# Expert weights in half-size transfers, spread over the masks and the first gathers

## What was changed

Each expert's weights are brought by two transfers of 128 x 640 instead of one of 128 x 1280. The sixteen pieces go out in order: one after each of the eleven masks, then one after each of the first five gathers. Experts 0 to 4 and the first half of expert 5 so start during the attention, the rest during the experts. `gate` waits for both halves.

```diff
 EXPERT_WIDTH = 2 * INNER + IT * HALF
+WEIGHT_PIECES = 2
+PIECE = EXPERT_WIDTH // WEIGHT_PIECES
...
-            for e in range(E):
-                sp.wait_ge(masked, e + 1)
-                sp.dma_start(weights[:, e, :], expert_w[e]).then_inc(in_expert[e], 16)
+            def load_piece(n):
+
+                e, part = divmod(n, WEIGHT_PIECES)
+                columns = slice(part * PIECE, (part + 1) * PIECE)
+                sp.dma_start(weights[:, e, columns], expert_w[e][:, columns]).then_inc(in_expert[e], 16)
+
+            for n in range(N_UNITS):
+                sp.wait_ge(masked, n + 1)
+                load_piece(n)
+            for n in range(N_UNITS, E * WEIGHT_PIECES):
+                sp.wait_ge(gathered, n - N_UNITS + 1)
+                load_piece(n)
             sp.wait_ge(result_ready, 1)
...
             def gate(e):
-                pe.wait_ge(in_expert[e], 16)
+                pe.wait_ge(in_expert[e], 16 * WEIGHT_PIECES)
```

## The computation

```python
h = _layernorm(x) * (1 + ca) + sa
x = x + ga * attention(h, Wq, Wk, Wv, Wo)        # causal, 16 heads of 8, rotary positions
h = _layernorm(x) * (1 + cb) + sb
x = x + gb * experts(h, gate_w, w_gate, w_up, w_down)

# experts: each of 8 experts takes the k = 128 tokens of highest affinity
affinity = softmax(h @ gate_w.T)
gating, idx = top_k(affinity.T, k)
x_in = h[idx]
y = (silu(x_in @ w_gate.T) * (x_in @ w_up.T)) @ w_down.T
out[idx] += gating * y
```

## The kernel as it stood

| what | before |
|---|---|
| time, median of 3 runs | 117.55 us (117.0 to 117.73) |
| profiled execution, span of its slowest core (core 1) | 115.8 us |
| spans of the eight cores | 113.0 to 115.8 us |
| TensorE (PE) busy | 101.3 us, 88% |
| VectorE (DVE) busy | 77.0 us, 66% |
| ScalarE (ACT) busy | 53.4 us, 46% |
| GpSimd (POOL) busy | 35.6 us, 31% |
| chain that ended last | PE 77%, DVE 13%, issue 6% |
| expert weights: eight issues, median time to landing | 4.5 us (4.3 to 7.9) |
| issues of the expert weights | 25.2 to 52.0 us |
| first read of the weights | 76.4 us |

### Its profile

One profiled execution on the slowest core, in us unless ns is written; L12 is line 12 of the kernel. 1 busy time (PEld: TensorE's weight loads), 2 busy tenths in 40 slices (PEclk: granted clock), 3 DMA queues, 4 the chain that ended last, 5 costly groups with the idle time before them and its releaser, 6 DMA issues.

```text
span 115.8 us, 3974 instructions; the slowest of 8 cores (113.0 to 115.8 us)
## 1 busy us (share of the span) xinstructions
PE 101.3 (88%) x1600; PEld 81.4 (70%) x1600; DVE 77.0 (66%) x267; ACT 53.4 (46%) x122; POOL 35.6 (31%) x90
## 2 busy tenths in 40 slices
PE   0389999999999999999939765799999999999980
PEld 0348688877867757688727342599899899999960
DVE  4945589977878788723210489806897887978431
ACT  4451753465436516889750515453332532334410
POOL 6140279144061240662340036400303123033210
PEclk9999999999999999999995997559999999999999
DMA  1982000006422764068700000000000000000001
GB/s 44 214 238 95 0 6 0 3 6 225 127 107 55 216 230 189 3 189 203 294 7 6 0 0 0 0 0 6 0 8 0 0 6 0 0 6 0 6 3 45
DMA packets 2610, 7.34 MB, mean 63 GB/s; under 512 B 416, under 2 KB 928, under 8 KB 2592
## 3 DMA queue, kind: packets, MB, share of 16 engines
q1 hardware_dynamic: 2448, 7.07, 20.1%
q10 hardware_dynamic: 144, 0.01, 0.1%
HBM read 6.95 MB, written 0.13 MB: 61 GB/s over the span
## 4 chain that ended last, share of the span: by engine, by line
PE 77%; DVE 13%; issue 6%; ACT 1%; POOL 1%; DVEq 0%; ACTq 0%
PE bank L700 10%; PE bank L718 10%; PE bank L777 9%; PE bank L1007 7%; PE bank L1019 7%; PE bank L977 5%; PE bank L680 4%; PE bank L1033 3%; PE bank L704 3%; PE bank L1049 3%; DVE beats L1240 2%; DVE beats L1315 2%; PE bank L938 2%; PE bank L755 2%; DVE maxima L1167 2%
## 5 line engine op out<-in xcount | busy, mean ns | idle before, releaser
L1167 DVE TENSOR_REDUCE maxima<-bank 128x1 f32<-128x384 f32 (+3 forms) x44 | 25.4, 635 | 5.9 <-PE bank L704 5.9
L516 ACT ACTIVATE probs<-bank 128x512 f32<-128x512 f32 (+1 forms) x44 | 21.3, 563 | 11.5 <-PE bank L718 11.5
L389 POOL TENSOR_SCALAR_AFFINE_SELECT probs<-probs 128x512 f32<-128x512 f32 x15 | 9.3, 635 | 19.9 <-ACT probs L516 19.3
L777 PE MATMUL bank<-probs,v_sb 128*32 128x128 f32 x320 | 12.5, 297 | 2.0 <-issue 2.0
L700 PE MATMUL bank<-k_sets,q_pairs 32*128 32x256 f32 (+3 forms) x128 | 14.0, 461 | 0.3
L718 PE MATMUL bank<-q_pairs,k_sets 32*128 32x128 f32 x320 | 13.2, 285 | 0.2
L718 PEld LDWEIGHTS bank<-q_pairs,k_sets 32*128 32x128 f32 x320 | 11.0, 186 | 1.2 <-issue 0.9
L1315 DVE SCALAR_TENSOR_TENSOR beats<-bank,affinity,later 128x512 bf16<-128x512 f32 (+3 forms) x24 | 11.7, 545 | 0.0
L777 PEld LDWEIGHTS bank<-probs,v_sb 128*32 128x32 f32 x320 | 9.0, 117 | 3.7 <-issue 2.7
L467 POOL CAST y_parts<-y 128x64 bf16<-128x64 f32 x7 | 1.7, 237 | 27.4 <-DVE y L1366 27.4
L1007 PE MATMUL bank<-x_exp,weights 128*128 128x128 f32 x64 | 9.9, 302 | 0.0
(11 more groups left out here) (152 smaller groups left out, 173.4 us busy)
## 6 DMA issues: line engine op xcount, KB each, us to landing
weights<-in_expert_w SPq DMA_DIRECT2D x8, 640.0 KB, 4.5
rope_sb<-in_rope SPq DMA_DIRECT2D x2, 256.0 KB, 6.8
x_sb<-in_x SPq DMA_DIRECT2D x1, 256.0 KB, 3.5
attn_sb<-in_attn_w SPq DMA_DIRECT2D x1, 256.0 KB, 4.3
wmod_sb<-in_wmod SPq DMA_DIRECT2D x1, 256.0 KB, 6.8
wmod_sb<-in_wmod SPq DMA_DIRECT2D x1, 128.0 KB, 3.5
attn_sb<-in_attn_w SPq DMA_DIRECT2D x1, 128.0 KB, 6.6
out_x<-result SPq DMA_DIRECT2D x1, 128.0 KB, 1.7
```

The source lines that it names most:

```text
L389: last = pool.affine_select(out=w, in_=w, compare_op=ALU.is_ge, fill=0.0, base=0, pattern=[[0, RT], [1, 128]], channel_multiplier=-1)
L516: act.activation(probs[:, u % 4, i, 0:width(u)], bank[:, bank_of("exp", u, i), 0:width(u)], ACT.Exp, scale=SCALE).then_inc(free[bank_of("e ...
L777: last = pe.matmul(bank[rows(i), k, column:column + 128], v_sb[:, kt, SETS * i + j, :], probs[:, u % 4, i, at:at + 128], start=(u == WEIGH ...
L1167: dve.tensor_reduce(to, scores, AX.X, ALU.max).then_inc(free[bank_of("max", u, i)], 1)
```

## On the chip

The kernel now needs 1.4% less time.

| what | before | after |
|---|---|---|
| time, median of 5 runs each | 117.7 us (117.0 to 117.74) | 115.8 us (115.44 to 116.08) |
| ratio | | 0.9863, 95% interval 0.9821 to 0.9905 |
| profiled execution, spans of the eight cores | 113.0 to 115.8 us | 109.8 to 114.0 us |
| longest idle time of TensorE put down to issue, core 1 | 2.0 us | none at that place |
| first matmul of the first gather, over the cores | 70.0 to 74.0 us | 69.5 to 70.6 us |

The kernel became faster by 1.4%. The gain is there by the first gather: the latest core comes to it at 70.6 us instead of 74.0 us. Of these 3.4 us, 1.8 us are left at the end of the slowest core, since TensorE runs longer at the low clock behind that place than before.

A forecast was written before the change was run, and what follows sets the result against it. The prediction took TensorE to bound the kernel in both stages touched; core 1 gains about 2 + 1.5 us, but other cores then set the end, so 117.55 - 1.7 = 115.85 us. Likeliest 115.9 us, range 114.7 to 117.6.

The forecast's parts named there:

- The weights themselves were never waited for: Experts' stage: all weights landed before 60 us, first read at 76 us, so halving the transfers helps no reader directly.
- The stall of 2.0 us would shrink to 0 to 0.5 us: TensorE's idle time at 58.3 us, 2.02 us on the slowest core, was expected to shrink so on every core.
- an inference: At 58.3 us: TensorE's own instructions were read as arriving late behind 1.9 MB of weights.
- core 0 to lose nothing: At the instruction stalled near 58 us, cores 5, 3 and 2 lose 2.3, 1.2 and 1.0 us, core 0 nothing.
- the clock term: After the 58 us stall, clock 0.50 for over 2 us costs core 1 some 1.5 us, which it would gain.
- The end would be set by another core at 114.1 us: Kernel end: core 6, span 114.5 us with a stall of 0.4, leaves about 114.1 of 115.8 us.
- the sum of 115.85 us: Whole kernel: 117.55 us less 1.7 us gives 115.85 us.
- The rival: Gathers: instructions late by 2 us, twice, while TensorE is 100% busy, giving 119.9 us; slower by over 1% 0.09.
- nothing would hide it: Rival's step at the gathers: with TensorE 100% busy, instructions late by 2 us would add fully to the time.

## Review

### Why the prediction was right, and which of its steps failed

**The main cause.** TensorE's own instructions come by DMA, in packets of 16 KB. In the kernel before, three experts' weights (1.9 MB) were begun between 48.6 and 52.0 us, and the packet that TensorE needed at 58 us came out behind them, at 54.8 to 58.1 us instead of the 52.7 to 53.8 us that a kernel with no weights under way at that time shows. Six of eight cores then stood still for 0.4 to 2.3 us, and on the other two the same instruction came 0.4 us late; on all eight it started 1.3 to 1.5 us after the packet had ended. After the change the packet comes at 53.5 to 55.3 us, no core stands still, and the slowest core's span falls from 115.8 to 114.0 us. Loading three whole experts at the gathers instead gave the same time (115.81 us), and cutting the transfers in half without moving them brought the stall back on all eight cores (116.78 us, where the kernel before took 117.61 us on the same chip). The cause is the backlog, not the size of a transfer. Cores of the same mean clock show it without the play of the clock: at 0.996 and above their median span is 111.8 us before, 109.8 us after, 110.0 us with three whole experts at the gathers, and 111.8 us with the half-size transfers at the old moments.

**The weights themselves were never waited for: right.** In neither kernel does a wait for weights appear among TensorE's waits. The last half transfer is begun at 92.6 us on core 3, and transfers of this size landed in at most 3.9 us there; the expert it belongs to is first read at 107.1 us.

**The stall of 2.0 us would shrink to 0 to 0.5 us: right.** It is gone on all eight cores. The prediction called the late instructions an inference, because the profile had no moment of their packets. That was wrong: narrow windows of the DMA view of the kernel before show each packet, and its times on the eight cores, beside the starts of the stopped matmul, would have settled it beforehand. It also took core 0 to lose nothing, but there the matmul came 0.4 us late.

**Core 1 would gain 2 us from the stall and 1.5 us from the clock: the clock term failed.** Core 1 went from 115.8 to 113.7 us, 2.1 us, about the stall alone; its mean granted clock is 0.954 in both. Before, it ran at 0.50 (1.2 GHz) in two stretches, from about 61 to 64 us and from about 71 to 78 us. Now there is one, from about 69 to 79 us. Stretches at the edges, first before, then after:

```profile
60.00:62.00 2.00, 1.68 (x30) 1.23 (x29) 0.00 (x0) 0.00 (x0) 0.00 (x0) 0.70 0.03 8
64.00:66.00 2.00, 1.56 (x12) 0.88 (x8) 1.26 (x7) 1.25 (x5) 0.00 (x0) 0.95 0.00 0
70.00:72.00 2.00, 0.77 (x4) 0.42 (x3) 1.90 (x12) 1.20 (x6) 1.13 (x4) 0.76 0.00 0
76.00:78.00 2.00, 2.00 (x12) 1.79 (x13) 0.00 (x0) 1.10 (x2) 0.00 (x0) 0.54 0.00 0
...
68.00:70.00 2.00, 0.81 (x15) 0.63 (x15) 1.74 (x11) 1.44 (x2) 1.38 (x5) 0.76 0.00 0
78.00:80.00 2.00, 2.00 (x30) 1.92 (x28) 1.98 (x10) 1.01 (x2) 0.00 (x0) 0.68 0.26 59
```

Core 1 spends about 10 us at the low clock in either kernel. It came to the first gather 4.3 us earlier (69.7 instead of 74.0 us) and gave 2.2 us of that back in the experts. The loss only moved, and taking the stall away gave no clock back on this core.

**The end would be set by another core at 114.1 us: right in size.** It was 114.0 us, and the sum of 115.85 us met 115.8 us. But the core expected to be there, core 6, which had 114.5 us with a stall of 0.4 us, came to 109.8 us, because its clock stayed at 0.997. Core 3 took its place with the clock at 0.954. That the number was met is in part luck: in the changed kernel cores at 0.967 to 0.970, the clock that core 6 had before, end at 112.3 us (median of 11). The sum held since some core draws the low clock nearly every time: in all 13 executions of the changed kernel and of the two others that spread the transfers, the slowest core had a mean clock of 0.953 or 0.954. One execution of the kernel before, in which no core was under 0.969, took 114.85 us, less than any of the changed kernel.

**The rival, late code packets that stop TensorE during the experts: it did not happen.** TensorE was busy for 10.00 of 10.00 us from 80 to 90 and from 90 to 100 us with the weights at 28% and 16% of the DMA engines. Even whole transfers of 640 KB at the gathers gave no idle time, although on one core a packet came about 4.5 us after TensorE had begun the 256 instructions before its own: these took 9.8 us there, against 5.0 us for the 256 before the stall at 58 us. So packets can come late there, but the step "nothing would hide it" was wrong. The kernel with all transfers back in the attention, but spread, took the same 115.81 us as the one with three at the gathers.

**How much a stall costs the kernel depends on which core it meets.** With the same backlog made at 25 us instead, TensorE stopped before 36 us on five cores, by up to 1.4 us, yet the time was 115.92 us. In the profiled execution the core that lost 1.1 us had a mean clock of 0.967 and came to 113.7 us, and a core with no stall and 0.953 came to 113.5 us: a stall on a core with clock to spare adds little to the time.

### What to carry to other kernels

When TensorE stops for "issue" in the middle of a dense stretch, look at the DMA engines in the microseconds before it: if a queue of bulk transfers drains just before it goes on, the instructions may stand behind them. Spread transfers that nobody waits for, so that no three are begun within a few microseconds while TensorE uses up its instructions fast; their size matters less than what is queued. Check all cores, since the same backlog cost between 0 and 2.3 us, and narrow windows of the DMA view show the instruction packets themselves.

### What the runs showed of the hardware that was not expected

**An instruction packet waits for much of what is queued, not for one small packet of it.** With no weights under way it began 0.3 to 1.0 us after TensorE had started the 256 instructions before its own; with a backlog of three experts this was 2.5 to 5.2 us, and with the same backlog in halves 3.4 to 5.0 us. It did not wait for all of the backlog: on core 5 of the kernel before hardly any weights were still to begin behind it, on core 4 0.5 MB. The Trainium skill, "DMA: Bandwidth & Descriptors", section "Queues, rings and completion order", states that each DMA engine takes turns between its queue rows, one packet of several descriptors at a time. By that rule, with a packet no larger than one transfer's share, half-size transfers should have let the instructions in sooner; the runs show no shorter delay, and here the measurement decides. The traces have no moment at which the packet was asked for, so how it is queued stays open.

**Backlog matters by the rate at which instructions are used.** If TensorE's instructions are counted in order of start, each 256th of them is a place where a new packet can be needed: over all cores of the six kernels 25 such starts came over 0.25 us after the one before, all at the 956th, the 1724th or the 1980th, and the views of waits show TensorE idle for "issue" nowhere else from 12 us on. The distances are 768 and 256, multiples of 256. In each of the 25 cases the instruction started 1.3 to 1.6 us after its packet had ended, 2.2 to 3.0 us after it had begun. The 256 instructions before the 1980th ran in 5.0 to 5.1 us, those before the 956th in 5.5 us. On core 1 of the kernel before the packet began 5.0 us after the first of these 256, and 5.0 + 2.4 - 5.1 us gives the 2.3 us by which TensorE went on late. In the experts 256 instructions took 7.7 us and more, so a packet could come later without harm. A backlog of three experts in that stage was not tried.

**The granted clock differs between cores that do the same.** From 66 to 68 us TensorE was busy for 0.78 us on core 3 and 0.84 us on core 6 of the changed kernel; from 70 to 72 us they had clocks of 0.50 and 1.00. Views of stretches, core 6:

```profile
66.00:68.00 2.00, 0.84 (x4) 0.36 (x4) 1.93 (x12) 1.44 (x7) 0.98 (x5) 1.00 0.00 0
70.00:72.00 2.00, 1.84 (x26) 1.67 (x23) 0.93 (x5) 1.42 (x3) 0.00 (x0) 1.00 0.26 45
72.00:74.00 2.00, 2.00 (x27) 1.73 (x26) 0.97 (x6) 0.60 (x1) 0.00 (x0) 1.00 0.33 127
```

Core 6 ended at 109.8 us and core 3 at 114.0 us. That difference of 4.2 us is larger than the whole gain of the change, and it goes by core and execution, not by kernel: core 0 of the changed kernel ended at 114.0 us with 0.954 in one execution and at 109.8 us with 0.998 in another.

**Half-size transfers cost DMA time.** The queue of the weights took 20.1% of the DMA engines' time over 115.8 us before and 23.6% over 114.0 us after, for the same 7.07 MB. The kernel that moved whole transfers took 20.7% and had the same time, 115.81 us.
